# Row 0's norm by pairs of tiles, its first projections in the score banks, later dots and ranks, and transposed outputs copied by ScalarE

**Profile.** The page is one execution under the profiler, slowest core; times in us unless marked ns, Lnnn a source line. Parts: engine busy times, 40 slices in busy tenths (PEclk is TensorE's granted clock), DMA queues, the critical chain, the costliest instruction groups (busy, mean ns, idle before and its releaser), DMA issues.

```text
span 3478.1 us, 96362 instructions; the slowest of 8 cores (3450.5 to 3478.1 us)
## 1 busy us (share of the span) xinstructions
PE 3129.3 (90%) x39184; PEld 1974.3 (57%) x39184; DVE 1778.4 (51%) x3457; ACT 2269.3 (65%) x2600; POOL 384.5 (11%) x385
## 2 busy tenths in 40 slices
PE   3648889899988999999998999999999999999987
PEld 1424467457654557755764555754765556755753
DVE  6676643662276673375248476267226554155123
ACT  3447766786555786687565687677655687677653
POOL 1331000100022100100012200010002200000011
PEclk9879999999999999999999999999999999999998
DMA  5757844822355533432255633342326532242257
GB/s 169 180 117 151 178 132 127 166 94 77 99 133 121 146 107 117 123 111 81 92 135 107 151 105 109 112 134 90 107 80 127 102 109 65 91 101 65 76 100 131
DMA packets 205655, 401.55 MB, mean 115 GB/s; under 512 B 90672, under 2 KB 94960, under 8 KB 195056
## 3 DMA queue, kind: packets, MB, share of 16 engines
q1 hardware_dynamic: 183328, 306.18, 28.0%
q0 software_dynamic: 21904, 89.21, 16.2%
HBM read 300.06 MB, written 146.64 MB: 128 GB/s over the span
## 4 chain that ended last, share of the span: by engine, by line
PE 71%; DVE 17%; DMA 6%; issue 2%; ACT 2%; SPq 1%; DVEq 0%; POOLq 0%; POOL 0%
PE ps_f L820 14%; PE ps_s L832 12%; PE ps_v L848 11%; PE ps_f L760 11%; PE ps_f L811 10%; PE ps_f L771 6%; PE ps_f L803 5%; DMA xst<-x 2%; ACT attn L878 2%; DVE junk L998 2%; DVE xnb L963 2%; DVE junk L999 2%; DVE gs L1025 1%; DVE gy L1035 1%; DVE bn L943 1%
## 5 line engine op out<-in xcount | busy, mean ns | idle before, releaser
L878 ACT ACTIVATE attn<-ps_s 128x1024 bf16<-128x1024 f32 x2048 | 1981.3, 1022 | 1093.4 <-PE ps_s L832 1091.7
L848 PEld LDWEIGHTS ps_v<-v_sb,attn 128*128 128x128 bf16 x16384 | 627.5, 98 | 244.5 <-issue 121.9
L848 PE MATMUL ps_v<-v_sb,attn 128*128 128x65 bf16 x16384 | 679.2, 194 | 85.9 <-DVE ostg L1116 75.7
L832 PE MATMUL ps_s<-q_sb,k_sb 64*128 64x512 bf16 x4096 | 639.9, 386 | 38.8 <-ACT attn L878 37.5
L820 PEld LDWEIGHTS ps_f<-w_sb,h_sb 128*128 128x128 bf16 x8192 | 463.7, 98 | 109.5 <-issue 109.3
L760 PE MATMUL ps_f<-xn_T,wq_sb 128*128 128x512 bf16 x2048 | 500.0, 388 | 25.1 <-DVE k_sb L1062 10.6
L820 PE MATMUL ps_f<-w_sb,h_sb 128*128 128x128 bf16 x8192 | 505.6, 221 | 6.2 <-DVE h_sb L1020 4.1
L811 PE MATMUL ps_f<-xng_T,w_sb 128*128 128x512 bf16 x2048 | 493.0, 385 | 15.5 <-DVE gy L1035 9.3
L760 PEld LDWEIGHTS ps_f<-xn_T,wq_sb 128*128 128x128 bf16 x2048 | 183.8, 99 | 322.1 <-issue 147.5
L811 PEld LDWEIGHTS ps_f<-xng_T,w_sb 128*128 128x128 bf16 x2048 | 182.2, 98 | 302.8 <-issue 122.3
L1035 DVE TENSOR_SCALAR gy<-ps_f,hb 128x512 f32<-128x512 f32 x256 | 192.2, 751 | 214.8 <-PE ps_f L811 211.6
(11 more groups left out here) (88 smaller groups left out, 1884.0 us busy)
## 6 DMA issues: line engine op xcount, KB each, us to landing
w_sb<-w1d SPq DMA_DIRECT2D x256, 256.0 KB, 2.9
w_sb<-w2d SPq DMA_DIRECT2D x64, 1024.0 KB, 4.9
out<-ost POOLq DMA_DIRECT2D x64, 512.0 KB
xst<-x SPq DMA_DIRECT2D x48, 512.0 KB, 5.6
out<-xst SPq DMA_DIRECT2D x48, 512.0 KB, 4.6
wq_sb<-wqkvd SPq DMA_DIRECT2D x92, 256.0 KB
tok<-od SPq DMA_DIRECT2D x64, 256.0 KB
od<-ostg SPq DMA_DIRECT2D x126, 128.0 KB
```

The source lines that it names most:

```text
L832: mm = eng.matmul(ps_s[i][:, par * 512:(par + 1) * 512], k_sb[64 * par:64 * par + 64, p % 2, kt * 128:(kt + 1) * 128], q_sb[64 * par:64 * ...
L848: mm = eng.matmul(ps_v[:, par, q * 65:(q + 1) * 65], attn[:, g % 2, i, par, q * 128:(q + 1) * 128], v_sb[:, p % 2, kt, par, 0:65], start=( ...
L878: eng.activation(attn[:, g % 2, i].rearrange("p a q -> p (a q)"), ps_s[i][:, :], AF.Exp, scale=0.125)._wait_ge(*SCORE.at((g, i))).then_inc ...
```

**Timings so far.**

| what | value |
|---|---|
| measured time, median of 3 (lowest, highest) | 3497.28 us (3490.26, 3594.23) |
| the profiled execution's own time | 3479.64 us |
| its span, slowest core | 3478.1 us (cores 3450.5 to 3478.1) |
| PE, ACT, DVE, POOL busy | 3129.3 us (90%), 2269.3 (65%), 1778.4 (51%), 384.5 (11%) |
| granted TensorE clock, mean of the slowest core | 0.964 |
| exponentials (`attn`, ACT L878), x2048 | mean 1022 ns; 8 done by 120 us, 70 by 240 us |
| PE values (L848) waited for DVE `ostg` | 75.7 us, 27 times, longest 18.9 us |
| PE output projection (L803) waited for DVE `oT` | 13.0 us |
| ACT in the norm of row 0, one tile | `xn` 1.24 us, `xn_T` 1.00 us |
| DMA of `b1r` issued at 6.58 us | landed at 21.9 us |

**Reference program.**

```python
xn = _layernorm(x)                                    # x: (32, 2048, 1024)
q, k, v = (xn @ w.T + b, split into 16 heads of 64)
attn = softmax(q @ k.T / 8) @ v                       # per head, 2048 x 2048
a = attn @ wo.T + bo
scores = xn @ w_router                                # (32, 2048)
top_scores, top_idx = top_k(scores, 1024)
h = gelu(xn[top_idx] @ W1 + b1)                       # 1024 -> 4096
out = x + a + xn
out[top_idx] += sigmoid(top_scores) * (h @ W2 + b2)
```

**Modification.**

- Row 0's statistics are scaled for two tiles at once, and every scaling has fewer instructions: one step of Newton's method after the power where there were two, no tile for the negative mean, and the score of a tile is multiplied by its scale once for all tiles.
- The 12 projections ahead of step 0 go to the four halves of the two score banks; ScalarE takes q and k out of them, VectorE takes v. They are put in between the transposes in another order. The identity has a signal of its own, and the biases are loaded after tile 9 of x where they were loaded after tile 4.
- In row 0 dots come one a step (two a step before), ranks start at step 20 and come two in three steps (step 12, one a step), the feed-forward starts at step 51 (36). In later rows ranks come one in three steps (one in two), the feed-forward starts at step 55 (44), the norm of the next row 4 steps later.
- The transposed attention output `oT` is copied from its bank by ScalarE (by VectorE before).

```diff
...
             units += [("xt", r, t) for t in range(4 * n + 8, 4 * n + 12)]
+    return units
+def very_first_projections():
+    units = [("xt", 0, t) for t in range(5)]
+    for n in range(4):
+        for i, w in enumerate("qkv"):
+            units.append((w, 0, 0, n))
+            if n < 3:
+                units.append(("xt", 0, 4 * n + 5 + i))
+        if n < 2:
+            units.append(("xt", 0, 4 * n + 8))
     return units
...
         self.fill = [[] for _ in range(self.N + 1)]
-        self.before = [u for u in first_projections(0)]
+        self.before = very_first_projections()
         self.after = [("p7", R - 1, 3)]
         self.step = {u: -1 for u in self.before}
+        self.early = [u for u in self.before if u[0] != "xt"]
         for r in range(R):
...
     def first_ffn(self, r):
-        return r * ROWSTEPS + (36 if r == 0 else 44)
+        return r * ROWSTEPS + (51 if r == 0 else 55)
...
         if kind in ("ot", "o"):
-            return self.rows_stored(r, unit[2]) + 3
+            return self.rows_stored(r, unit[2]) + (5 if r == self.R - 1 else 3)
         if kind == "p7":
...
     def ln_step(self, r, t):
-        return (r - 1) * ROWSTEPS + 16 + 12 * t
+        return (r - 1) * ROWSTEPS + 20 + 12 * t
     def rank_step(self, r, t):
-        return r * ROWSTEPS + (12 + t if r == 0 else 4 + 2 * t)
+        return r * ROWSTEPS + (20 + 3 * t // 2 if r == 0 else 3 + 3 * t)
...
             k0 = self.rank_step(r, 0)
-            put(sp, k0 - (2 if r == 0 else 4), "scld", r)
+            put(sp, max(k0 - 4, r * ROWSTEPS) if r else 18, "scld", r)
             for t in range(16):
...
         for t in range(16):
-            put(vec, t // 2, "dot0", t)
-            put(pool, t // 2 + 1, "base", 0, t)
-            put(sp, t // 2 + 2, "basest", 0, t)
-        put(act, 9, "gate", 0)
-        put(vec, 8, "turn", 0)
-        put(sp, 9, "scst", 0)
+            put(vec, t, "dot0", t)
+            put(pool, t + 1, "base", 0, t)
+            put(sp, t + 2, "basest", 0, t)
+        put(act, 17, "gate", 0)
+        put(vec, 16, "turn", 0)
+        put(sp, 17, "scst", 0)
...
     bv_sb = sb("bv_sb", [128, 2, 128])
-    half = sb("half", [128, 1])
+    half = sb("half", [128, 2])
     bn6 = sb("bn6", [128, 2, 6])
...
     ve, r0, rt = sb("ve", [128, ST]), sb("r0", [128, ST]), sb("rt", [128, ST])
-    nm, nmr, r1p = sb("nm", [128, ST]), sb("nmr", [128, ST]), sb("r1p", [128, ST])
+    nmr, r1p = sb("nmr", [128, ST]), sb("r1p", [128, ST])
     r_sb, dots = sb("r_sb", [128, ST]), sb("dots", [128, ST])
...
+    def early_bank(u):
+        j = plan.early.index(u)
+        return ps_s[j // 2 % 2][:, j % 2 * 512:j % 2 * 512 + 512]
+    def left_early(u):
+        return (VEC if u[0] == "v" else ACT).at(("early", u))
+    def projected(u):
+        return left_early(u) if u in plan.early else VEC.at(("out of bank", plan.turn[u]))
     def end_bank(q):
...
         u = plan.turns[turn]
-        if u[0] == "xt" and u[1] == 0:
+        if u[0] == "ot" or u[0] == "xt" and u[1] == 0:
             return ACT.at(("out of bank", turn))
...
-        eng.dma_start(out=id_sb[:, :], in_=id_h).then_inc(*CONST.up("all", 16))
+        eng.dma_start(out=id_sb[:, :], in_=id_h).then_inc(*IDL.up("ident", 16))
         for t in range(ST):
             eng.dma_start(out=x0[:, t, :], in_=x_hbm[0, t * 128:(t + 1) * 128, :]).then_inc(*X0[t].up((0, t), 16))
-            if t == 4:
+            if t == 9:
                 for dst, src in ((bq_sb, bq_h), (bk_sb, bk_h), (b1_sb, b1_h)):
...
-        def power(r, t):
+        def power(r, t, n=1):
             eng.wait_ge(*VEC.at(("var", r, t)))
-            eng.tensor_tensor(r0[:, t:t + 1], ve[:, t:t + 1], half[:, 0:1], ALU.pow).then_inc(*POOL.up(("pow", r, t)))
+            eng.tensor_tensor(r0[:, t:t + n], ve[:, t:t + n], half[:, 0:n], ALU.pow).then_inc(*POOL.up(("pow", r, t)))
...
                 bank_free(u)
-            bank = ps_f[plan.turn[u] % 2]
+            bank = early_bank(u) if u in plan.early else ps_f[plan.turn[u] % 2]
             if kind in ("q", "k"):
...
             if c == 0 and j == 0:
-                eng.wait_ge(*VEC.at(("out of bank", plan.turn["k", r, p, 3])))
+                eng.wait_ge(*projected(("k", r, p, 3)))
+                if g == 0:
+                    for u in plan.early[-4:]:
+                        eng.wait_ge(*left_early(u))
             for i in range(2):
...
                 gelu(u[1], u[2], 33 + 2 * u[3])
-        eng.wait_ge(*CONST.at("all"))
+            elif u[0] == "ot":
+                _, r, mt = u
+                turn = plan.turn[u]
+                eng.activation(oT[:, mt % 2], ps_t[turn % 2][:, :, :], AF.Identity)._wait_ge(*FILL.at(u)).then_inc(*ACT.up(("out of bank", turn)))
+                ACT.name_now(("oT", r, mt))
+        def early(u):
+            kind, _, _, n = u
+            dst, bias = (q_sb, bq_sb) if kind == "q" else (k_sb, bk_sb)
+            if u == plan.early[0]:
+                eng.wait_ge(*CONST.at("all"))
+            eng.activation(dst[:, 0, n * 512:(n + 1) * 512], early_bank(u), AF.Identity, bias=bias[:, 0:1])._wait_ge(*FILL.at(u)).then_inc(*ACT.up(("early", u)))
         for t in range(ST):
...
                 empty0(eng, t - 1)
+            if t > 4 and t % 4 == 1:
+                early(("q", 0, 0, t // 4 - 1))
+            if t > 4 and t % 4 == 2:
+                early(("k", 0, 0, t // 4 - 1))
         empty0(eng, ST - 1)
+        early(("q", 0, 0, 3))
+        early(("k", 0, 0, 3))
         exps(0)
...
-        def stats(r, t):
+        def moments(r, t):
             eng.wait_ge(*landed_x(r, t))
...
             v(eng.bn_aggr(mv[:, t, :], bn6[:, :, :]))
+        def stats(r, t):
+            moments(r, t)
             if r > 0 and t == 0:
...
             eng.wait_ge(*POOL.at(("pow", r, t)))
-            for src, dst in ((r0, rt), (rt, r_sb)):
-                v(eng.tensor_mul(dst[:, c], src[:, c], src[:, c]))
-                v(eng.tensor_mul(dst[:, c], dst[:, c], ve[:, c]))
-                v(eng.tensor_scalar(dst[:, c], dst[:, c], -0.5, 1.5, ALU.mult, ALU.add))
-                v(eng.tensor_mul(dst[:, c], dst[:, c], src[:, c]))
-            v(eng.tensor_scalar(nm[:, c], mv[:, t, 0:1], -1.0, None, ALU.mult))
-            v(eng.tensor_mul(nmr[:, c], nm[:, c], r_sb[:, c]))
+            v(eng.scalar_tensor_tensor(rt[:, c], r0[:, c], ve[:, c], r0[:, c], ALU.mult, ALU.mult))
+            v(eng.tensor_scalar(rt[:, c], rt[:, c], -0.5, 1.5, ALU.mult, ALU.add))
+            v(eng.tensor_mul(r_sb[:, c], rt[:, c], r0[:, c]))
+            v(eng.scalar_tensor_tensor(nmr[:, c], mv[:, t, 0:1], -1.0, r_sb[:, c], ALU.mult, ALU.mult))
             v(eng.tensor_scalar(r1p[:, c], r_sb[:, c], 1.0, None, ALU.add), ("r1p", r, t))
+        def scale_two(t):
+            c = slice(t, t + 2)
+            eng.wait_ge(*POOL.at(("pow", 0, t)))
+            v(eng.tensor_mul(rt[:, c], r0[:, c], r0[:, c]))
+            v(eng.tensor_mul(rt[:, c], rt[:, c], ve[:, c]))
+            v(eng.tensor_scalar(rt[:, c], rt[:, c], -0.5, 1.5, ALU.mult, ALU.add))
+            v(eng.tensor_mul(r_sb[:, c], rt[:, c], r0[:, c]))
+            v(eng.scalar_tensor_tensor(nmr[:, c], mv[:, c, 0:1].rearrange("p t c -> p (t c)"), -1.0, r_sb[:, c], ALU.mult, ALU.mult))
+            v(eng.tensor_scalar(r1p[:, c], r_sb[:, c], 1.0, None, ALU.add), ("r1p", 0, t))
+            VEC.name_now(("r1p", 0, t + 1))
...
             c = slice(t, t + 1)
-            v(eng.scalar_tensor_tensor(xnb[:, t % 2, :], x_tile(r, t), nm[:, c], wr_sb[:, :], ALU.add, ALU.mult, accum_out=dots[:, c]), ("dot", r, t))
-            v(eng.tensor_mul(sc[:, r % 2, c], dots[:, c], r_sb[:, c]), ("score", r))
+            v(eng.scalar_tensor_tensor(xnb[:, t % 2, :], x_tile(r, t), mv[:, t, 0:1], wr_sb[:, :], ALU.subtract, ALU.mult, accum_out=dots[:, c]), ("dot", r, t))
...
+            v(eng.tensor_mul(sc[:, r % 2, :], dots[:, :], r_sb[:, :]), ("score", r))
             if r > 0:
...
                 VEC.name_now(("xngT", r, m))
-            elif kind == "ot":
-                _, r, mt = u
-                v(eng.tensor_copy(oT[:, mt % 2], ps_t[turn % 2][:, :, :]), out)
-                VEC.name_now(("oT", r, mt))
             elif kind == "p7":
...
         v(eng.memset(v_sb[:, :, :, :, 64:65], 1.0), "ones")
-        units = list(plan.before)
-        def projections0():
-            while units and units[0][0] != "xt":
-                unit(units.pop(0))
-        for t in range(ST):
-            stats(0, t)
+        def early(u):
+            _, _, _, n = u
+            if n == 0:
+                eng.wait_ge(*BVL[0].at(0))
+            eng.wait_ge(*FILL.at(u))
+            v(eng.tensor_add(v_sb[:, 0, 4 * n:4 * n + 4, :, 0:64], early_bank(u).rearrange("p (t h c) -> p t h c", t=4, h=2),
+                             bv_sb[:, 0, :].rearrange("p (h c) -> p h c", h=2).unsqueeze(1).to_broadcast([128, 4, 2, 64])), ("early", u))
+        for t in range(0, ST, 2):
+            moments(0, t)
```

(70 more changed lines are left out.)

**Forecast.** TensorE was taken to set the time over the whole span, but VectorE ahead of step 0, where the change acts. Gains of 38, 32 and 5 us sum to 75: 3497 - 75 = 3422 us, 8 in 10 between 3385 and 3464.

**Outcome.** The kernel now needs 1.2% less time.

| | before | after |
|---|---|---|
| time, median (lowest, highest) | 3493.77 us (3486.18, 3594.23), 4 runs | 3451.72 us (3445.77, 3543.51), 4 runs |
| ratio of the two | | 0.9883, 95% interval 0.9853 to 0.9912 |
| span of the profiled execution, slowest core | 3478.1 us | 3445.0 us |
| mean granted clock of that core | 0.964 | 0.962 |

The kernel became 42 us faster, 1.2%; forecast were 75 us.

What follows compares the result with a forecast made beforehand.

Steps and rivals of the forecast that it cites:

- The start: Ahead of step 0: statistics by pairs bring the first exponential from 110 to near 70 us; gain about 38 us.
- The first 35 steps: Row 0 to step 35: VectorE's work, spread out, fits steps of 2.5 us, not 3.7; gain about 32 us.
- The light steps before the later feed-forward: Row 0, ahead of the delayed feed-forward: they cost some 5 us, within the first steps' 32 us gain.
- The leaner scaling of later rows: Later rows: six tiny VectorE instructions fewer a tile, off the path; within about 5 us of gain together with the copies.
- The copies: Later rows: part of 13 us of waiting saved, against 64 ScalarE copies of 1.0 us before exponentials; within about 5 us gain.
- The way to a slower kernel: All four rows: delayed feed-forward and ScalarE copies cost TensorE some 95 us, giving 3517 us; slower by over 2%: 0.03.

Runs made afterwards that it cites:

- The two parts of the change: Changed kernel with all moved steps and the VectorE `oT` copies put back: 3414.1 us; kernel before with the moved steps alone: 3517.1 us, ratio 1.0097.

**Why the prediction had the direction and the range right and the size wrong.**

The kernel took 3451.72 us against 3493.77 us, ratio 0.9883 (0.9853 to 0.9912); forecast were 3422 us within 3385 to 3464. The measured gain is a sum of three parts. The first exponential comes 38 us earlier (the traces of both kernels). The leaner scaling of rows 1 to 3 gives 34 us (run alone in the kernel before). The moved steps take 30 us back (run alone in the kernel before), and what costs among them are the places of the ranks in rows 1 to 3: with these alone put back the changed kernel's 8 cores ended 31 us earlier in the mean. 38 + 34 - 30 = 42 us. The forecast of 75 us lacked the gain of the scaling and the loss by the ranks, about 30 us each, and had 32 us for the first steps, of which 9 us were left at the end of row 0.

**The start, forecast 38 us: right.** By pairs of tiles VectorE needs fewer tiny instructions (159 ns each for one tile, 161 ns for two), ScalarE becomes the next limit (busy 18.6 of the 20 us from 40 to 60 us), and the first exponential comes at 70.4 us where it came at 108.7 us, mean of the cores. How much of it the pairs give and how much the new place of the first projections wasn't run apart.

The tiny instructions fit the Trainium skill, page "VectorE: DVE Perf Modes", section "The TRN2 errata — SBUF-src ops pay a fixed extra latency per instruction": VectorE operations that read SBUF are slower than specified by a fixed cost for each instruction, not by a constant factor. By that rule, the trace agrees: 159 ns for one element a partition, 161 ns for two.

**The first 35 steps, forecast 32 us: wrong.** The step said that spread out, VectorE's work fits steps of 2.5 us and only part of the wait for two DMAs stays. Up to step 24 it nearly did, at 2.65 us a step: the lead grew by 25 us, to 63.6 us. Then came a longer wait for DMAs than in the kernel before. The step had read the store and load of the scores, 18 us, as a wait of that length; in the kernel before VectorE had other work and waited for them for 4.5 us; TensorE's longest waits there, 12.4 and 18.9 us, were for divisions that stood in VectorE's queue behind ranks. In the changed kernel it stood 17.3 us waiting for the first x tile of row 1 and 5.1 us more for the score row, whose store took 18.7 us (9.98 us before), and TensorE idled 24.1 us for one division. With everything some 60 us earlier and the same data to move, the DMA engines were 99% busy from 120 to 140 us. In a kernel that left out 7.3 MB of row 0's first stores, the store of the scores took 11.9 us and steps 20 to 28 took 33.3 us and not 42.6. At step 36 the steps had won 23 us of the 32.

**The light steps before the later feed-forward, forecast 5 us: wrong, the term was too small.** Steps 48 to 56, where row 0's feed-forward now starts, took 41.5 us where they took 24.2 us: 17 us lost. Step 52 alone took 17.2 us; TensorE waited 6.5 us in it for gathered tokens (core 0), but no run priced this start alone, and the rest of its cause stays open. At the end of row 0, 9 us are left of what the steps had won. No gain shows in the time either: the changed kernel took 3414.6 and 3420.3 us with the later rows' ranks and feed-forward and the copies put back, and 3414.1 us in one execution with every moved step put back.

**The leaner scaling of later rows, forecast as off the path: wrong, and the largest miss in the sum.** It was counted, with the copies, within 5 us. Alone, in the kernel before, it gave 34 us (ratio 0.9901, 0.9877 to 0.9924). VectorE is only half busy on average, but in its order of work the norm stands ahead of divisions and of copies that empty TensorE's banks. Seven instructions a tile (six in the scaling, one of the score) started about 0.19 us apart are 1.3 us. The steps four and five behind the start of a norm tile, which comes every twelve steps, got shorter by 12.8 and 11.5 us in rows 1 and 2, and the others did not.

**The ranks of later rows, not in the sum at all: missed.** The prediction spoke of the feed-forward's later start and the copies as the dangers. With the ranks alone put back to one in two steps, late start and ScalarE copies kept, the kernel took 3415.3 and 3437.3 us (the mean over its 8 cores is 31 us under the changed kernel's); with the copies alone put back it took 3449.0 us. So in rows 1 to 3 neither danger showed, and the places of the ranks cost about 30 us. One in three steps puts two of a row's 16 ranks into the last step of a block of 8, just ahead of the division; one in two, from an even step on, never does. A rank of 3.3 us then stands in front of the division, TensorE waits 2.5 us, and its granted clock falls to half. With those two ranks one step earlier the kernel took 3426.3, 3427.7 and 3447.7 us, and the mean over its 8 cores is 14 us under the changed kernel's: a little under half of the 31 us. The rest was not separated; steps 49, 55 and 56 of row 1 are still longer than with the old pace (4.0, 4.4 and 4.8 us against 2.9, 2.9 and 3.3), and their cause stays open.

**The copies, forecast to give and cost about the same: nothing measured speaks against it.** With the copies alone put back on VectorE the kernel took 3449.0 us (3442.9 to 3468.1), and 3451.7 us with them on ScalarE.

**The way to a slower kernel, 95 us through late feed-forward and copies:** refuted for rows 1 to 3 by the two executions that kept both and took 3415.3 and 3437.3 us. That the moved steps could cost more than they give was real all the same: alone, in the kernel before, they made it 30 us slower (ratio 1.0097), by a way that wasn't named.

The two errors of about 30 us, the scaling and the ranks, had opposite signs. That is luck: with the loss and without the gain the kernel would have ended near 3452 + 34 = 3486 us, an estimate, and outside the range. The chance of 0.54 for more than 2% rested on the 32 us of the first steps.

**What to carry to other kernels.**

An engine at 50% busy can still set the time where its queue is in order and others wait for some of its entries: for each entry that another engine waits for, look at what stands right in front of it, not at the share. When periodic work is dealt to steps, check its period against the period of the waits (3 against 8 meets, 2 from an even step doesn't). When a stage is brought forward, ask whether its transfers can come forward too: here the same bytes in less time made VectorE wait 22 us for transfers where it had waited 4.5 us. And read a wait from the idle time of the engine that waits, not from the length of the transfers.

**What the runs showed of the hardware.**

- A transfer of 8 KB took 10.0 us from issue to landing in the kernel before, 18.7 us in the changed one and 11.9 us with 7.3 MB less stored by then: its size alone did not set its time.
- A wait of 2.5 us cost TensorE more than 2.5 us. In the changed kernel's row 1 (core 0, steps 32 to 48) the mean granted clock was 0.94, and 1.00 with the ranks elsewhere. The first line below is of the changed kernel, the second of the one with the later ranks put back, for the same steps (window, its length, busy time of PE, PEld, DVE, ACT and POOL, granted clock, DMA share, GB/s):

```profile
1018.80:1072.60 53.80, 48.25 (x474) 25.61 (x480) 37.09 (x77) 35.44 (x38) 11.23 (x12) 0.94 0.46 92
```

```profile
1009.30:1058.60 49.30, 46.96 (x483) 24.54 (x480) 31.75 (x66) 35.54 (x38) 12.33 (x13) 1.00 0.57 114
```

  The lower level is a half: from 1052 to 1054 us, right behind the wait, the granted clock was 0.50. Eight matmuls of 512 columns took 1.90 us before the wait and 2.36 us across the rise behind it. The Trainium skill, page "TensorE: Matmul & The Clock Gate", section "Part 1: The HAM clock gate", has two levels, 1.2 and 2.4 GHz, set by how busy TensorE was recently. By that rule, the trace agrees: in the traces of the kernels before and after every stretch of the granted clock stands at 1.00 or 0.50 of full speed, and the lowered one here follows an idle time.
- The two parts of the change added up: -72 us (a single execution) and +30 us, run apart, made the -42 us of both together.
